# The state rows of a selective scan in another order: entry before batch, instead of batch before entry

## The chip, the cores and the metric

The kernel runs on one core of a Trainium2 chip, in float32. The metric is the device time of one execution in microseconds (us); several runs of the kernel before stand below with their median.

## What is computed

One transformer block for 32 sequences of 256 tokens and 128 channels: a modulated layer norm, a selective scan (Mamba style) with a state of 32 entries per channel, a gated residual, a second norm, and a mixture of eight experts (top 2) with a shared expert. What the change touches is the scan. With `xs` the convolved input, cut from the reference:

```python
A  = -exp(clip(A_log, -5, 2))              # [D, N], N = 32 entries
Bm = xs @ B_w.T + B_b                      # [batch, L, N]
Cm = xs @ C_w.T + C_b
dt = clip(softplus(xs @ dt_w.T + dt_b), 0.001, 0.2)
# for each token t:
state = clip(state * exp(dt_t[:, :, None] * A) + dt_t[:, :, None] * B_t[:, None, :] * x_t[:, :, None], -10, 10)
y_t   = einsum('bn,bdn->bd', C_t, state)
```

## The kernel before

The 256 steps are cut into 16 chunks of T = 16 steps. All 32 sequences (NB) go through a step together. The state of one step is held as 8 groups (BG) of 4 sequences (BQ): a group is a tile of 128 partitions (4 sequences times 32 entries) by 128 channels. Before the change, row `b * 32 + n` of a group is sequence b, entry n.

Work on five chunks overlaps: while chunk c is scanned, chunk c + 2 is normed, chunk c + 1 is prepared (projection, convolution, dt, B, C), chunk c - 1 is finished (gate, output projection, second norm, router) and chunk c - 2 goes through the experts. Each engine has one program, written out in order for the 20 values of c; within one, k = 0 to 15 counts the scan steps, and the tables `UP_AT`, `DECAYS_AT`, `EXP_TABLE_AT` and `WORK` say at which k the work of the other stages stands. Engines meet by semaphores alone, and every engine works strictly in its own order.

What happens in one scan step, and where:

- ScalarE (ACT) has made the decays exp(dt * A) before: `decays`, line 535, one ACTIVATE for each entry n and half chunk, 256 values a partition (8 steps of 32 sequences), with the entry's `neg_a` column as the scale. There are 64 a chunk. 32 of them, the first half of the next chunk, stand in one run between the expert activations (`gelu`, line 544) of k = 8 and of k = 11. 19 stand at the turn of the chunk (k = 15, 0 and 1), 13 at k = 5 and 6.
- TensorE (PE) turns each group's 128x128 block of decays into PSUM (`turn_decays`, line 930). VectorE (DVE) multiplies by the old state (line 720). TensorE adds dt * x * B (`add_inputs`, line 950) with `b_rows` as one operand: B spread over 32 rows with a mask by GpSimd (POOL, `b_half`, line 381, two of 128x1024 for each half chunk). DVE clips into `state` (line 729), and TensorE sums over the entries with `c_diag` (`read_out`, line 969).
- `c_diag` is made for half a chunk at a time: TensorE computes C into the PSUM tile `work` (uses `c0` and `c1`, line 992), and DVE adds the bias and multiplies by `group_mask` (`c_diagonal`, line 701), writing 4 adjacent values of every 32.
- Between the steps of the scan TensorE runs the experts: `up` (line 1044) into the two PSUM tiles `up_ps`, which ACT empties by `gelu`, and `down` (line 1031) into `work`, which DVE empties (line 744) and POOL adds up (line 489). `up` of the next expert waits until `gelu` has read `up_ps`. `up` number 6 and 7 stand at k = 11 and 12.

The tile in which ACT writes the decays, and the line that reads it:

```python
decay = sb("decay", [P, TOK, N])           # TOK = 512 (step, sequence) pairs
nc.scalar.activation(decay[:, tokens, n], dt[:, tokens], ACT.Exp, scale=neg_a[:, n:n + 1])
nc.tensor.matmul(scan_ps[...], decay[:, at:at + BQ, :].rearrange("p b n -> p (b n)"), ident[:, :], is_transpose=True)
```

Of the kernel before, what the change touches and what calls it, by code (L numbers as in the profile page):

```python
# [26 lines left out]
ALU = mybir.AluOpType  # L27
ACT = mybir.ActivationFunctionType

NB, L, D, N, K = 32, 256, 128, 32, 4  # L30
F, E, MOD = 256, 8, 6
P = 128
T = 16
TOK = T * NB
NT = TOK // P
SPT = P // NB
CH = L // T
BQ = P // N
BG = NB // BQ
HT = T // 2  # L40
# [3 lines left out]
ROWS = 32  # L44
# [75 lines left out]
def adaln_block(nc, x, in_w, in_b, conv_w, conv_b, a_log, b_w, b_b, c_w, c_b, dt_w, dt_b, out_w, out_b,  # L120
                ln_g, ln_beta, wg, wu, wd, c_t, wmod, out):
    ctx = ExitStack()
    with ctx:
        def sb(name, shape, dt=F32):
            return ctx.enter_context(nc.sbuf_tensor(name, shape, dt))

        def ps(name, shape):
            return ctx.enter_context(nc.psum_tensor(name, shape, F32))
# [5 lines left out]
        in_w_sb = sb("in_w_sb", [P, 2 * D])  # L134
        dt_w_sb = sb("dt_w_sb", [P, D])
        b_w_sb = sb("b_w_sb", [P, N])
        c_w_sb = sb("c_w_sb", [P, N])
        out_w_sb = sb("out_w_sb", [P, D])
        wg_sb = sb("wg_sb", [P, E])
        wu_sb = sb("wu_sb", [P, EX, F])  # L140
# [5 lines left out]
        neg_a = sb("neg_a", [P, N])  # L146
        c_b_col = sb("c_b_col", [P, 1])
# [4 lines left out]
        ident = sb("ident", [P, P])  # L152
# [8 lines left out]
        row_mask = sb("row_mask", [P, ROWS])  # L161
        group_mask = sb("group_mask", [P, BQ])
# [17 lines left out]
        xs = sb("xs", [P, TOK])  # L180
        z_act = sb("z_act", [P, 2, TOK])
        dt_raw = sb("dt_raw", [P, TOK])
        dt = sb("dt", [P, TOK])
# [1 line left out]
        scratch = sb("scratch", [P, TOK])  # L185
        dtx_tok = sb("dtx_tok", [P, NT, D])
        b_tok = sb("b_tok", [P, NT, N])
        b_rows = sb("b_rows", [P, NT, ROWS, N])


        c_diag = sb("c_diag", [P, T * BG, NB])
        decay = sb("decay", [P, TOK, N])

        state = sb("state", [P, 2, BG * D])

# [34 lines left out]
        work = ps("work", [P, TOK])  # L230
# [5 lines left out]
        diag_set = sem("diag_set")  # L236
# [3 lines left out]
        set_up = sem("set_up")  # L240
# [23 lines left out]
        decay_made = [sem("decay_made0"), sem("decay_made1")]  # L264
# [43 lines left out]
        def rows(t):  # L308
            return slice(t * NB, (t + 1) * NB)
# [40 lines left out]
        def _(pool):  # L350
# [24 lines left out]
            def b_half(half, q):  # L375

                pool.wait_ge(b_kept, q + 1)
                if not isinstance(q, int) or q >= 1:
                    pool.wait_ge(added, HALVES * (T * (q - 1) + HT * (half + 1)))
                for j in (2 * half, 2 * half + 1):  # L380
                    last = nc.gpsimd.tensor_tensor(b_rows[:, j, :, :],  # L381
                                                   b_tok[:, j, :].unsqueeze(1).broadcast_to([P, ROWS, N]),
                                                   row_mask[:, :].unsqueeze(2).broadcast_to([P, ROWS, N]), ALU.mult)
                last.then_inc(rows_done[half], 1)

            def body(c):
# [119 lines left out]
        def _(act):  # L506
# [20 lines left out]
            def decays(half, q, n0, n1):  # L527

                if n0 == 0:
                    act.wait_ge(dt_done, q + 1)  # L530
                    if not isinstance(q, int) or q >= 1:
                        act.wait_ge(decay_turned, HALVES * (T * (q - 1) + HT * (half + 1)))
                for n in range(n0, n1):
                    tokens = slice(half * HT * NB, (half + 1) * HT * NB)
                    nc.scalar.activation(decay[:, tokens, n], dt[:, tokens], ACT.Exp, scale=neg_a[:, n:n + 1]).then_inc(decay_made[half], 1)  # L535

            def gelu(e, q):
                for f in range(FT):
# [92 lines left out]
        def _(dve):  # L631
# [1 line left out]
            dve.wait_ge(params_in, 16 * len(params))  # L633
            nc.vector.tensor_scalar(neg_a[:, :], neg_a[:, :], -5.0, 2.0, ALU.max, ALU.min).then_inc(set_up, 1)
            nc.vector.memset(edge[:, 0, :], 1.0).then_inc(set_up, 1)
            nc.vector.memset(group_mask[:, :], 0.0).then_inc(set_up, 1)
            dve.wait_ge(set_up, 4)
            nc.vector.memset(edge[:, 0, CH - 1:CH], 0.0).then_inc(set_up, 1)
            for i in range(BQ):
                nc.vector.memset(group_mask[i * N:(i + 1) * N, i:i + 1], 1.0).then_inc(set_up, 1)  # L640
            nc.vector.memset(eps_t[:, :], EPS).then_inc(set_up, 1)
            nc.vector.memset(minus_half[:, :], -0.5).then_inc(set_up, 1)
            nc.vector.memset(zero_t[:, :], 0.0).then_inc(set_up, 1)
# [1 line left out]
            nc.vector.memset(state[:, 1, :], 0.0).then_inc(set_up, 1)  # L645
            for e in range(E):
                nc.vector.memset(iota_e[:, 0, e:e + 1], float(e)).then_inc(set_up, 1)
            n = 4 + 1 + BQ + 5 + E
            dve.wait_ge(a_exp, 1)
            nc.vector.tensor_scalar(neg_a[:, :], neg_a[:, :], -1.0, None, ALU.mult).then_inc(set_up, 1)  # L650
            n += 1
# [47 lines left out]
            def c_diagonal(half):  # L699

                nc.vector.scalar_tensor_tensor(
                    out=c_diag[:, half * HT * BG:(half + 1) * HT * BG, 0:BQ],
                    in0=work[:, 0:HT * BG].unsqueeze(2).broadcast_to([P, HT * BG, BQ]), scalar=c_b_col[:, 0:1],
                    in1=group_mask[:, :].unsqueeze(1).broadcast_to([P, HT * BG, BQ]),
                    op0=ALU.add, op1=ALU.mult).then_inc(work_read, 1)

# [196 lines left out]
        def _(pe):  # L903
# [16 lines left out]
            def turn_decays(k, q):  # L920

                n = T * q + k
                if k % HT == 0:
                    pe.wait_ge(decay_made[k // HT], N * (q + 1))
                for i in range(HALVES):
                    if not isinstance(q, int) or n >= 1:
                        pe.wait_ge(state_done, HALVES * (n - 1) + i + 1)
                    for g in range(i * HG, (i + 1) * HG):
                        at = place_of(k, g)
                        last = nc.tensor.matmul(scan_ps[:, g // 2, g % 2 * D:(g % 2 + 1) * D],  # L930
                                                decay[:, at:at + BQ, :].rearrange("p b n -> p (b n)"), ident[:, :],
                                                start=(g % 2 == 0), stop=True, is_transpose=True, skip_group_check=True)
                    last.then_inc(decay_turned, 1)

            def add_inputs(k, q):

                n = T * q + k
                if k == 0:
                    pe.wait_ge(work_read, work_count("dtx0", q - 1))
                    pe.wait_ge(rows_done[0], q + 1)  # L940
                if k == HT:
                    pe.wait_ge(work_read, work_count("dtx1", q))
                    pe.wait_ge(rows_done[1], q + 1)
                j = k // SPT
                for i in range(HALVES):
                    pe.wait_ge(decayed, HALVES * n + i + 1)
                    for g in [*range(i * HG, (i + 1) * HG, 2), *range(i * HG + 1, (i + 1) * HG, 2)]:
                        strip = slice(g // 2 * ROWS, (g // 2 + 1) * ROWS)
                        at = k % SPT * BG + g % 2 * BQ
                        last = nc.tensor.matmul(scan_ps[:, g // 2, g % 2 * D:(g % 2 + 1) * D],  # L950
                                                b_rows[strip, j, at:at + BQ, :].rearrange("p b n -> p (b n)"),
                                                dtx_tok[strip, j, :], start=False, stop=True, skip_group_check=True)
                    last.then_inc(added, 1)

# [24 lines left out]
            def use(name, c):  # L979

                free_work(name, c)
                if name in ("dtx0", "dtx1"):
                    q = c + 1 if name == "dtx0" else c
                    pe.wait_ge(dtx_done, q + 1)
                    last = turn(lambda j: dtx[:, j * P:(j + 1) * P], (2 * int(name[-1]), 2 * int(name[-1]) + 1))
                elif name in ("c0", "c1"):
                    q = c + 1 if name == "c0" else c
                    pe.wait_ge(xs_done, q + 1)
                    half = int(name[-1]) * TOK // 2
                    rows_in = xs[:, half:half + TOK // 2].rearrange("p (g b) -> p g b", b=BQ)  # L990
                    for i in range(BQ):
                        last = nc.tensor.matmul(work[rows(i), 0:HT * BG], c_w_sb[:, :], rows_in[:, :, i], start=True, stop=True)
                elif name == "turn":
                    pe.wait_ge(h_done, c + 3)
                    last = turn(lambda j: h[:, j, :], range(NT))
                elif name == "turn_next":
                    last = turn(lambda j: h[:, j, :], [NT])
                elif name == "xc":
                    last = nc.tensor.matmul(work[:, :], in_w_sb[:, 0:D], h_t[:, 0:TOK], start=True, stop=True)
                elif name == "xc_next":  # L1000
                    last = nc.tensor.matmul(work[:, 0:NB], in_w_sb[:, 0:D], h_t[:, TOK:], start=True, stop=True)
                elif name == "z":
                    last = nc.tensor.matmul(work[:, :], in_w_sb[:, D:], h_t[:, 0:TOK], start=True, stop=True)
                elif name == "dt":
                    pe.wait_ge(xs_done, c + 2)
                    last = nc.tensor.matmul(work[:, :], dt_w_sb[:, :], xs[:, :], start=True, stop=True)  # L1006
                elif name == "b":
                    for j in range(NT):
                        last = nc.tensor.matmul(work[:, j * N:(j + 1) * N], xs[:, j * P:(j + 1) * P], b_w_sb[:, :],
                                                start=True, stop=True)  # L1010
                elif name == "turn_y":
                    pe.wait_ge(y_kept, c)
                    last = turn(lambda j: y_tok[:, j, :], range(NT))
                elif name == "proj":
                    for j in range(NT):
                        last = nc.tensor.matmul(work[:, j * D:(j + 1) * D], yz[:, j * P:(j + 1) * P], out_w_sb[:, :],  # L1016
                                                start=True, stop=True)
                elif name == "turn2":
                    pe.wait_ge(h2_step, 2 * c)
                    last = turn(lambda j: h2[:, j, :], range(NT))  # L1020
                elif name == "logits":
                    for j in range(NT):
                        last = nc.tensor.matmul(work[:, j * E:(j + 1) * E], h2_t[:, j * P:(j + 1) * P], wg_sb[:, :],  # L1023
                                                start=True, stop=True)
# [97 lines left out]
```

## Time and profile before

| | us |
|---|---|
| median of 3 runs | 1489.48 (1487.82 to 1490.13) |
| profiled execution, its own time | 1491.29 |
| profiled execution, its span | 1489.4 |
| busy in the span: PE / DVE / ACT / POOL | 1340.8 / 981.9 / 937.2 / 724.1 |

The span runs from the first to the last instruction of the profiled execution, and all times of rows are counted from its start. "Busy" is the time in which at least one instruction of an engine ran. A granted clock of 1.00 is the full speed of TensorE (2.4 GHz), 0.50 half of it.

### The profile page before, as it was taken

The numbers are of one execution on the slowest core, as the hardware profiler recorded it, in microseconds if no ns is written. First come the engines' busy times: TensorE is split into PE (matmuls) and PEld (weight loads), VectorE is DVE, ScalarE is ACT, GpSimd is POOL, SyncE is SP. The second block draws the span as 40 slices with busy tenths as digits, with TensorE's granted clock in tenths as the row PEclk, the third lists the DMA queues.
The fourth block names the chain that finished last, engine by engine and source line by source line (L and its number), as shares of the span: only waits on it lengthen the run. The fifth ranks groups of instructions, "written<-read, shape, count | busy, mean of one in ns | idle before, by whom it ended". The sixth has DMA issues, their size and how long they took to land.

```text
span 1489.4 us, 35298 instructions
## 1 busy us (share of the span) xinstructions
PE 1340.8 (90%) x14164; PEld 991.2 (67%) x14164; DVE 981.9 (66%) x2376; ACT 937.2 (63%) x1667; POOL 724.1 (49%) x619
## 2 busy tenths in 40 slices
PE   2388799999999999999999999999999999999987
PEld 0266667677676767767676776767676676777655
DVE  3377867576667757676776767677576667767541
ACT  1885677565767756576675657677565767753331
POOL 2534435636365563636556363645636365532363
PEclk7599999999999999999999999999999999999999
DMA  3000000000000000000000000000000000000000
GB/s 105 15 1 9 10 7 9 16 9 16 1 13 12 9 16 8 15 3 12 13 9 16 9 16 2 16 9 9 16 9 16 2 8 9 9 9 9 8 7 8
DMA packets 31460, 18.46 MB, mean 12 GB/s; under 512 B 4929, under 2 KB 30913, under 8 KB 31041
## 3 DMA queue, kind: packets, MB, share of 16 engines
q1 hardware_dynamic: 30000, 15.58, 3.8%
q8 instruction: 112, 1.84, 0.5%
q10 hardware_dynamic: 1296, 0.63, 0.2%
q14 instruction: 52, 0.42, 0.1%
HBM read 12.00 MB, written 4.19 MB: 11 GB/s over the span
## 4 chain that ended last, share of the span: by engine, by line
PE 60%; ACT 30%; DVE 4%; issue 4%; POOL 1%; DMA 0%; ACTq 0%; POOLq 0%; DVEq 0%
ACT decay L535 22%; PE up_ps L1044 16%; PE work L1031 13%; PE scan_ps L930 10%; PE scan_ps L950 8%; PE y_ps L969 5%; PE work L976 2%; ACT L544 2%; DVE state L729 1%; PE work L1006 1%; ACT hid L544 1%; ACT L522 1%; PE work L1016 1%; ACT L622 1%; PE work L1023 1%
## 5 line engine op out<-in xcount | busy, mean ns | idle before, releaser
L535 ACT ACTIVATE decay<-dt,neg_a 128x256 f32<-128x256 f32 x1024 | 537.8, 713 | 0.6 <-DVE dt L813 0.2
L720 DVE TENSOR_TENSOR scan_ps<-scan_ps,state 128x512 f32<-128x512 f32 x512 | 332.8, 693 | 171.8 <-PE scan_ps L930 169.7
L489 POOL TENSOR_TENSOR acc<-acc,scaled 128x512 f32<-128x512 f32 x128 | 163.3, 1276 | 502.8 <-DVE scaled L744 499.4
L729 DVE TENSOR_SCALAR state<-scan_ps 128x512 f32<-128x512 f32 x512 | 329.8, 686 | 81.4 <-PE scan_ps L950 79.5
L544 ACT ACTIVATE hid<-up_ps 128x512 f32<-128x512 f32 x288 | 167.4, 596 | 340.4 <-PE up_ps L1044 340.0
L1044 PE MATMUL up_ps<-h_t,wu_sb 128*128 128x512 f32 x576 | 295.8, 639 | 37.3 <-ACT hid L544 37.3
L930 PEld LDWEIGHTS scan_ps<-ident,decay 128*128 128x128 f32 x2048 | 244.5, 148 | 109.2 <-issue 59.3
L930 PE MATMUL scan_ps<-ident,decay 128*128 128x128 f32 x2048 | 298.3, 288 | 19.8 <-ACT decay L535 13.3
L1031 PE MATMUL work<-wd_sb,hid 128*128 128x128 f32 x2304 | 284.8, 277 | 4.6 <-DVE scaled L744 3.9
L1031 PEld LDWEIGHTS work<-wd_sb,hid 128*128 128x128 f32 x2304 | 272.4, 193 | 12.2 <-issue 5.5
L950 PE MATMUL scan_ps<-dtx_tok,b_rows 32*128 32x128 f32 x4096 | 232.6, 297 | 20.7 <-DVE scan_ps L720 20.3
L950 PEld LDWEIGHTS scan_ps<-dtx_tok,b_rows 32*128 32x128 f32 x4096 | 181.2, 186 | 90.6 <-DVE scan_ps L720 55.5
L1044 PEld LDWEIGHTS up_ps<-h_t,wu_sb 128*128 128x128 f32 x576 | 104.1, 202 | 127.5 <-issue 73.5
L744 DVE TENSOR_TENSOR scaled<-work,cw 128x512 f32<-128x512 f32 x128 | 88.5, 691 | 138.0 <-PE work L1031 138.0
L969 PE MATMUL y_ps<-state,c_diag 128*32 128x128 f32 x4096 | 166.4, 280 | 13.7 <-ACT y_tok L574 13.7
L969 PEld LDWEIGHTS y_ps<-state,c_diag 128*32 128x32 f32 x4096 | 97.1, 109 | 45.0 <-DVE state L729 16.0
L381 POOL TENSOR_TENSOR b_rows<-b_tok,row_mask 128x1024 f32<-128x1024 f32 x64 | 121.2, 1917 | 4.8 <-PE scan_ps L950 4.8
L522 ACT ACT_TABLE_LOAD x51 | 65.4, 1283 | 6.6 <-DVE gate_beta L676 5.7
L446 POOL TENSOR_TENSOR cv<-cv,scratch 128x512 f32<-128x512 f32 x48 | 61.2, 1274 | 3.8
L594 ACT ACTIVATE h_t<-work 128x512 f32<-128x512 f32 x16 | 9.6, 598 | 79.1 <-PE work L976 79.1
L441 POOL TENSOR_TENSOR scratch<-xc,conv_w_sb 128x512 f32<-128x512 f32 x48 | 50.0, 1042 | 17.3 <-DVE xc L784 15.9
L544 ACT ACT_TABLE_LOAD x43 | 55.2, 1283 | 1.1 <-PE work L1031 0.4
(119 smaller groups left out, 1018.1 us busy)
## 6 DMA issues: line engine op xcount, KB each, us to landing
x_in<-in_x SPq DMA_DIRECT2D x64, 64.0 KB, 2.0
x_res<-in_x SPq DMA_DIRECT2D x64, 64.0 KB, 2.0
out_y<-acc SPq DMA_DIRECT2D x64, 64.0 KB, 1.8
wu_sb<-in_wu SPq DMA_DIRECT2D x1, 1152.0 KB, 7.5
wd_sb<-in_wd SPq DMA_DIRECT2D x1, 1152.0 KB, 9.8
hid<-in_wmod ACTq DMA_DIRECT2D x1, 384.0 KB, 5.0
x_in<-in_x SPq DMA_DIRECT2D x16, 16.0 KB, 1.8
in_w_sb<-in_in_w SPq DMA_DIRECT2D x1, 128.0 KB, 2.3
```

Of the source, the lines that this page charges most:

```text
L381: last = nc.gpsimd.tensor_tensor(b_rows[:, j, :, :], b_tok[:, j, :].unsqueeze(1).broadcast_to([P, ROWS, N]), row_mask[:, :].unsqueeze(2).b ...
L489: nc.gpsimd.tensor_tensor(acc[:, :, :], acc[:, :, :], scaled[:, e % 2, :].rearrange("p (j d) -> p j d", j=NT), ALU.add).then_inc(acc_step, 1)
L535: nc.scalar.activation(decay[:, tokens, n], dt[:, tokens], ACT.Exp, scale=neg_a[:, n:n + 1]).then_inc(decay_made[half], 1)
L544: nc.scalar.activation(hid[:, e % HBUF, f, :], up_ps[f][:, :], ACT.Gelu).then_inc(gelu_done[f], 1)
L720: nc.vector.tensor_tensor(half_of(i), half_of(i), rows_of_state(k + 1, i), ALU.mult).then_inc(decayed, 1)
L729: nc.vector.tensor_scalar(rows_of_state(k, i), half_of(i), -CLIP, CLIP, ALU.max, ALU.min).then_inc(state_done, 1)
L744: nc.vector.tensor_tensor(scaled[:, e % 2, :].rearrange("p (j d) -> p j d", d=D), work[:, :].rearrange("p (j d) -> p j d", d=D), cw[:, :, ...
L930: last = nc.tensor.matmul(scan_ps[:, g // 2, g % 2 * D:(g % 2 + 1) * D], decay[:, at:at + BQ, :].rearrange("p b n -> p (b n)"), ident[:, : ...
L950: last = nc.tensor.matmul(scan_ps[:, g // 2, g % 2 * D:(g % 2 + 1) * D], b_rows[strip, j, at:at + BQ, :].rearrange("p b n -> p (b n)"), dt ...
L969: last = nc.tensor.matmul(y_ps[rows(tile), k // SPT, :], blocks[:, at:at + NB], state[:, k % 2, g * D:(g + 1) * D], start=(place == 0), st ...
L1031: last = nc.tensor.matmul(work[:, j * D:(j + 1) * D], hid[:, e % HBUF, f, j * P:(j + 1) * P], wd_sb[:, e, f, :], start=(f == 0), stop=(f = ...
L1044: nc.tensor.matmul(up_ps[f][:, :], wu_sb[:, e, f * P:(f + 1) * P], h2_t[:, :], start=True, stop=True)\
```

## The change

A row of a group is now `n * 4 + b`: entry first, sequence inside. The decays of the four sequences of a group lie side by side in `decay`, so that each ACTIVATE writes 64 runs of 4 adjacent values instead of 256 values that lie 32 values apart. `b_rows`, `group_mask`, the C weights and the C bias follow the new order. The C weights are laid out four times on the host (each column repeated), so that one matmul of 128 output rows and 256 columns takes the place of four matmuls of 32 output rows and 64 columns each. `group_mask` is made by a reduction over `row_mask` in place of five memsets. The same numbers are computed.

```diff
-        c_w_sb = sb("c_w_sb", [P, N])
+        c_w_sb = sb("c_w_sb", [P, N * BQ])
-        b_rows = sb("b_rows", [P, NT, ROWS, N])
+        b_rows = sb("b_rows", [P, NT, ROWS // BQ, N, BQ])
-        decay = sb("decay", [P, TOK, N])
+        decay = sb("decay", [P, TOK // BQ, N, BQ])
...
-                    last = nc.gpsimd.tensor_tensor(b_rows[:, j, :, :],
-                                                   b_tok[:, j, :].unsqueeze(1).broadcast_to([P, ROWS, N]),
-                                                   row_mask[:, :].unsqueeze(2).broadcast_to([P, ROWS, N]), ALU.mult)
+                    last = nc.gpsimd.tensor_tensor(
+                        b_rows[:, j, :, :, :],
+                        b_tok[:, j, :].unsqueeze(1).unsqueeze(3).broadcast_to([P, ROWS // BQ, N, BQ]),
+                        row_mask[:, :].rearrange("p (a b) -> p a b", b=BQ).unsqueeze(2).broadcast_to([P, ROWS // BQ, N, BQ]),
+                        ALU.mult)
...
-                    nc.scalar.activation(decay[:, tokens, n], dt[:, tokens], ACT.Exp, scale=neg_a[:, n:n + 1]).then_inc(decay_made[half], 1)
+                    groups = slice(half * HT * BG, (half + 1) * HT * BG)
+                    nc.scalar.activation(decay[:, groups, n, :], dt[:, tokens].rearrange("p (g b) -> p g b", b=BQ), ACT.Exp,
+                                         scale=neg_a[:, n:n + 1]).then_inc(decay_made[half], 1)
...
-            nc.vector.memset(group_mask[:, :], 0.0).then_inc(set_up, 1)
+            dve.wait_ge(diag_set, P // ROWS + 1)
+            nc.vector.tensor_reduce(group_mask[:, :], row_mask[:, :].rearrange("p (a b) -> p b a", b=BQ),
+                                    mybir.AxisListType.X, ALU.add).then_inc(set_up, 1)
-            for i in range(BQ):
-                nc.vector.memset(group_mask[i * N:(i + 1) * N, i:i + 1], 1.0).then_inc(set_up, 1)
...
-                    in0=work[:, 0:HT * BG].unsqueeze(2).broadcast_to([P, HT * BG, BQ]), scalar=c_b_col[:, 0:1],
+                    in0=work[:, 0:HT * NB].rearrange("p (g b) -> p g b", b=BQ), scalar=c_b_col[:, 0:1],
...
-                                                decay[:, at:at + BQ, :].rearrange("p b n -> p (b n)"), ident[:, :],
+                                                decay[:, at // BQ, :, :].rearrange("p n b -> p (n b)"), ident[:, :],
...
-                                                b_rows[strip, j, at:at + BQ, :].rearrange("p b n -> p (b n)"),
+                                                b_rows[strip, j, at // BQ, :, :].rearrange("p n b -> p (n b)"),
...
-                    rows_in = xs[:, half:half + TOK // 2].rearrange("p (g b) -> p g b", b=BQ)
-                    for i in range(BQ):
-                        last = nc.tensor.matmul(work[rows(i), 0:HT * BG], c_w_sb[:, :], rows_in[:, :, i], start=True, stop=True)
+                    last = nc.tensor.matmul(work[:, 0:TOK // 2], c_w_sb[:, :], xs[:, half:half + TOK // 2],
+                                            start=True, stop=True)
...
-        "c_w": g["attn_C_w"].T,
-        "c_b": np.tile(g["attn_C_b"], BQ).reshape(P, 1),
+        "c_w": np.repeat(g["attn_C_w"].T, BQ, axis=1),
+        "c_b": np.repeat(g["attn_C_b"], BQ).reshape(P, 1),
```

## Rows read from the trace of the kernel before

**Rows 1.** The page: busy time of each engine, share of the span, instructions.

```profile
PE 1340.8 (90%) x14164; PEld 991.2 (67%) x14164; DVE 981.9 (66%) x2376; ACT 937.2 (63%) x1667; POOL 724.1 (49%) x619
```

**Rows 2.** The page: the chain that ended last, by line.

```profile
ACT decay L535 22%; PE up_ps L1044 16%; PE work L1031 13%; PE scan_ps L930 10%; PE scan_ps L950 8%; PE y_ps L969 5%; PE work L976 2%; ACT L544 2%; DVE state L729 1%; PE work L1006 1%; ACT hid L544 1%; ACT L522 1%; PE work L1016 1%; ACT L622 1%; PE work L1023 1%
```

**Rows 3.** PE's waits from 126 to 1310 us: total us, times, longest.

```profile
PE up_ps L1044 <- ACT hid L544: 34.4, 19, 2.2
PE y_ps L969 <- ACT y_tok L574: 13.7, 14, 1.0
```

**Rows 4.** ACT in order of time, parts of one chunk: start, us, what.

```profile
738.83 1.28 ACT L622 ACTIVATE xs<-cv,conv_b_sb 128x128 f32<-128x128 f32 x4
...
764.87 16.41 ACT L535 ACTIVATE decay<-dt,neg_a 128x256 f32<-128x256 f32 x32
...
782.60 1.08 ACT L544 ACTIVATE hid<-up_ps 128x512 f32<-128x512 f32 x2
```

**Rows 5.** PE in order of time, same chunk; in brackets idle time and its releaser.

```profile
738.40 1.13 PE L1003 MATMUL work<-h_t,in_w_sb 128*128 128x512 f32 x2
739.37 1.04 PE L930 MATMUL scan_ps<-ident,decay 128*128 128x128 f32 x8
...
775.60 0.41 PE L992 MATMUL work<-xs,c_w_sb 128*32 128x64 f32 x8
775.98 1.25 PE L930 MATMUL scan_ps<-ident,decay 128*128 128x128 f32 x8
777.07 1.88 PE L1044 MATMUL up_ps<-h_t,wu_sb 128*128 128x512 f32 x4
...
780.60 0.44 PE L976 MATMUL work<-ident,dtx 128*128 128x128 f32 x2
783.25 1.98 PE L1044 MATMUL up_ps<-h_t,wu_sb 128*128 128x512 f32 x4 [2.21 <-ACT hid L544]
```

**Rows 6.** Windows: stretch, length, busy PE PEld DVE ACT POOL, PE's granted clock.

```profile
542.26:629.51 87.25, 82.95 (x887) 61.94 (x887) 60.60 (x147) 58.37 (x104) 45.16 (x39) 0.96 0.04 11
716.33:801.90 85.57, 81.30 (x887) 60.61 (x887) 60.50 (x147) 58.35 (x104) 45.15 (x39) 0.98 0.04 11
```

**Rows 7.** Windows, same columns, around a wait and around a chunk's start.

```profile
692.54:695.95 3.41, 1.31 (x26) 0.75 (x22) 2.23 (x6) 3.38 (x7) 1.11 (x1) 1.00 0.00 0
695.95:699.36 3.41, 3.31 (x4) 1.41 (x5) 0.00 (x0) 1.41 (x4) 1.43 (x2) 0.50 0.02 5
...
719.85:723.25 3.40, 2.07 (x34) 1.45 (x32) 3.02 (x9) 3.40 (x8) 3.40 (x3) 1.00 0.08 18
723.25:726.67 3.42, 3.42 (x15) 2.65 (x12) 2.14 (x11) 3.42 (x10) 3.26 (x4) 0.50 0.03 7
```

**Rows 8.** Groups by line and shape: out<-in, count, busy us, mean ns, idle before.

```profile
L535 ACT ACTIVATE decay<-dt,neg_a 128x256 f32<-128x256 f32 x1024 | 537.8, 713 | 0.6 <-DVE dt L813 0.2
...
L381 POOL TENSOR_TENSOR b_rows<-b_tok,row_mask 128x1024 f32<-128x1024 f32 x64 | 121.2, 1917 | 4.8 <-PE scan_ps L950 4.8
L744 DVE TENSOR_TENSOR scaled<-work,cw 128x512 f32<-128x512 f32 x128 | 88.5, 691 | 138.0 <-PE work L1031 138.0
...
L622 ACT ACTIVATE xs<-cv,conv_b_sb 128x128 f32<-128x128 f32 x64 | 20.4, 390 | 6.5 <-POOL cv L446 6.3
...
L701 DVE SCALAR_TENSOR_TENSOR c_diag<-work,c_b_col,group_mask 128x256 f32<-128x256 f32 x32 | 15.3, 479 | 12.2 <-PE work L992 12.1
...
L606 ACT ACTIVATE dt_raw<-dt_raw 128x512 f32<-128x512 f32 x16 | 10.0, 623 | 1.6 <-DVE dt_raw L766 1.6
```

**Rows 9.** Weight loads of PE in order of time, at a chunk's start.

```profile
722.65 0.41 PEld L969 LDWEIGHTS y_ps<-state,c_diag 128*32 128x32 f32 x16 [1.14 <-DVE state L729]
```

**Rows 10.** POOL and DVE in order of time, around the spreading of B.

```profile
771.79 1.30 POOL L489 TENSOR_TENSOR acc<-acc,scaled 128x512 f32<-128x512 f32 x1
...
774.58 0.69 DVE L744 TENSOR_TENSOR scaled<-work,cw 128x512 f32<-128x512 f32 x1 [1.07 <-PE work L1031]
```

**Rows 11.** PE in order of time, before the first scan step of all.

```profile
63.90 1.97 PE L930 MATMUL scan_ps<-ident,decay 128*128 128x128 f32 x8 [13.31 <-ACT decay L535]
```

More of the change, by code:

```diff
@@ L647, in _ @@
                 nc.vector.memset(iota_e[:, 0, e:e + 1], float(e)).then_inc(set_up, 1)
-            n = 4 + 1 + BQ + 5 + E
+            n = 4 + 1 + 5 + E
             dve.wait_ge(a_exp, 1)
```

## The prediction

> **What bounds the kernel.** I read the busy times first [rows 1]: PE has work in 90% of the span, ACT in 63%, so ACT seems to have room. The chain of work that ended last says something else [rows 2]: 22% of the span runs through the decays on ACT. The two agree once one sees where PE stands still. The list of PE's waits [rows 3] names ACT twice: `up` (line 1044) waits for `gelu` 34.4 us in 19 places, `read_out` waits for `y_tok` 13.7 us in 14. The orders of time of ACT and PE for one chunk [rows 4, 5] show the first: 32 decays run without a break from 764.87 to 781.28, only then comes `gelu` number 6, and `up` number 7, which PE could start at 781.04 (end of the group that starts at 780.60), starts at 783.25. The reader is to see two parallel paths from k = 8 to k = 12, of which ACT's is 2.2 us the longer one. By the same list taken wait by wait, 13 chunks have this wait (28.4 us together) and six have a second one of 1.0 us (6.0 us), where `gelu` 0 follows the 19 decays at the turn of the chunk.
>
> A wait costs more than its length. The stretches of [rows 7] show PE at full clock up to 695.95, mostly idle in the wait (busy 1.31 us of 3.41), and then granted 0.50, the lower of the two levels (1.2 GHz), up to 699.36. 12 of the 13 waits are followed by such a dip. What it costs stands in two chunks with the same waits and the same dip at their start, one with this dip and one without [rows 6]: 87.25 - 85.57 = 1.68 us. The start of a chunk has a dip too in seven chunks (723.25 to 726.67, behind two short waits).
>
> **ACT's decays.** One ACTIVATE of 256 values takes 713 ns [rows 8], and 32 take 16.41 us [rows 4], so one starts (16.41 - 0.71) / 31 = 506 ns after the other. Exp itself isn't that slow: line 606 is an Exp from SBUF to SBUF of 512 adjacent values in 623 ns. Nor is the column operand: line 622 has one as well and needs 390 ns for 128 values. What sets line 535 apart is that each value lands 128 bytes from the last. It takes 2.8 ns a value, line 606 at most 623 / 512 = 1.2 ns.
>
> No row shows ACT writing runs of four. Bounds: at worst nothing changes (506 ns); at best runs of four cost what adjacent values cost. For that price I take line 622, also with a column operand: four of 128 values take 1.28 us [rows 4], so one starts (1.28 - 0.39) / 3 = 297 ns after the other, and 128 values more, at between 0.61 ns (lines 606 and 622 against each other, (623 - 390) / 384) and 1.2 ns a value, make 375 to 451 ns. I take 0.84 ns and so 404: the nearest evidence on 16-byte runs is DVE's `c_diag` write, 256 values in runs of four in 479 ns, below the 691 ns that DVE takes for 512 adjacent values [rows 8], so the runs are not paid like single values there. The Trainium skill, "SBUF — State Buffer", section Specifications (TRN2), has a rule for just this: SBUF has 16-byte lines, full rate needs at least two hits a line, each crossing to a new line pays. By it the old write has one hit a line and the new one four, so the full rate comes back and the sum is the one below; without it the sum would stay open between the two bounds.
>
> So a decay is 102 ns cheaper, a run of 32 is 3.3 us shorter. This is more than the 2.2 us wait needs: it is gone from 2.2 / 32 = 69 ns on (437 ns apart). `gelu` 6 then follows `up` 6 directly, which PE starts at 777.07; with its first half done about 778, a table load of 1.28 us if that still has to come, and 0.6 us for the ACTIVATE, it is ready about 780, a microsecond ahead of 781.04. Next late there is nothing that waits on ACT: PE goes on with its own queue, so the gain is the wait itself. Terms:
> - 13 waits for `gelu` 6: -28.4 us.
> - 12 dips behind them: 12 x 1.65 = -19.8 us (1.68 less a little for PE work that waits on DVE).
> - six waits for `gelu` 0: 19 x 0.102 = 1.9 us earlier against 1.0 us: -6.0 us.
> - the first run of 32 decays, before any scan step, in front of which PE idles 13.31 us [rows 11]: -3.3 us; two short waits of the first chunk behind 17 decays: -0.8 us.
> - the 13.7 us on `y_tok`: nine decays earlier make it 0.9 us earlier, but PE's weight load there is released by DVE's clip [rows 9], which ends at the same time. So about 0.1 us each: -1.5 us. The start of a chunk stays bound by the PE-DVE ping-pong, and I leave its seven dips as they are.
>
> **The C matmul.** Before: eight instructions of 64 columns, from 775.60 to the next line's 775.98, 0.38 us [rows 5]. After: two of 256 columns through a full 128x128 array. Two of 512 (line 1003) take 739.37 - 738.40 = 0.97 us, of which 0.11 us is the first weight load, so two of 256 take 0.43 + 0.11 = 0.54 us. +0.16 to +0.17 us on PE, which is the bound, 32 times: +5.4 us. The Trainium skill's "TensorEngine Tiling (Array Packing)", Theoretical Speedup, speaks against this edit: four 128x32 tiles can work in parallel, up to four times as fast, and the change gives them up. By it alone the old eight would take about 0.11 us and the edit would cost 32 x 0.43 = 13.8 us, and the whole would come to some 1444 us; the trace has 0.38 us for the old eight, so most of that packing was not being had.
>
> **B's spreading on POOL.** 1024 values in 1917 ns, one operand repeated along its inner run [rows 8]. The new shape still repeats one operand, but in runs of four. Bounds: 1.92 us as now, or the price of two full operands, 1.30 us for 512 (line 489), so 2.6 us. I take the upper one, and it is hidden: two stand in a row, +1.3 us, and the `acc` addition behind them ends at 773.09 while DVE's read that needs it starts at 774.58 [rows 10], released by PE; 1.49 us of cover. The pair of the other half chunk has k = 0 to 8 before it is wanted. If the cover were gone, POOL's surplus would pass to DVE's line 744, which stands before the clip of step 11, and from there to PE.
>
> **The rest.** Transposes, `add_inputs` and `read_out` read as many adjacent values as before; `c_diag` still writes runs of four: 0. `group_mask` as a reduction in place of five memsets, and 48 KB more of C weights among loads that end with a 384 KB one: before the first step, +0.3 us.
>
> **Sum.** -28.4 - 19.8 - 6.0 - 3.3 - 0.8 - 1.5 + 5.4 + 0.3 = -54.1 us. Span 1489.4 to 1435.3; the profiled execution's own 1491.29 to 1437.2; it is 1.8 us above the median of the runs, which goes to 1435.4.
>
> **Rivals.**
> - *The clock doesn't come back*: the wait goes, but dips come in other places instead, since the start of each chunk keeps its short waits. For: the dip at 723.25 [rows 7], behind waits that ACT's decays don't set. Against: 12 of the 13 waits for `gelu` 6 have a dip right behind them. Without the 19.8 us: 1455. Chance 0.15.
> - *Runs of four are only half as good* (455 ns): the run of 32 gets 1.6 us shorter, 0.6 us of the wait stays, the six others go. 13 x 0.6 = 8 us back, some of the dips too (up to 20), and 1.7 us at the start: 1445 to 1465. Chance 0.08.
> - *The write step isn't what costs*, ACT stays at 506 ns: only +5.4 + 0.3 is left, 1495. For: no row has ACT with this write; against: lines 606 and 622. Chance 0.05.
> - *The other side through POOL*: runs of four break its inner loop. Beyond 1.49 us for the pair DVE's line 744 stalls and with it the scan; the gain of 54 us over some 14 chunks, 3.9 us each, is used up at 5.4 us for the pair, 4.6 us an instruction. At three times the price (5.75 us each) the pair is 7.7 us longer, 6.2 us a chunk come through: 14 x 6.2 - 54 = +33 us, 1522. For: nothing but that the shape is new. Chance 0.03.
>
> **How the numbers follow.** My forecast, 1435.4, has the remaining 0.69; its own range is 1423 (decays 375 ns apart, 1 us more at the start, and the seven dips at chunk starts gone, 7 x 1.65) to 1447 (these dips in all 14 steady chunks, +11.6). The range for 8 in 10 reaches on to the clock rival and into the half-good one: 1420 to 1460, leaving out some 0.14. Differences under 0.2% (3 us) are what a measurement can't tell from none here. Faster: 0.69 + 0.15 + 0.08 = 0.92, less a little for what I overlook, 0.91; same 0.03 (a mix in which the C matmul eats a small gain); slower 0.06 (the third and fourth rivals less what they share).
>
> **What would show it.** In the profile after: line 535 near 490 ns and the run of 32 near 13 us; no wait of `up` number 7 on `gelu`, and no granted clock of 0.50 behind it; steady chunks of 82 to 84 us; line 992 with 64 instructions, about 0.54 us to the next line; line 381 between 1.9 and 2.6 us and no new wait of line 744 on POOL; ACT's busy time down by about 100 us, PE's by the dips. Wrong would be: line 535 at 713 ns; or line 535 short and the wait moved into a DVE or POOL wait at k = 11 to 13; or as many stretches at 0.50 as before.

## The result: 84.6 us faster, where 54.1 had been forecast

The changed kernel takes 1405.2 us (median of 4 runs, 1402.48 to 1408.36) against 1489.81 us of the kernel before (4 runs, 1487.82 to 1490.16): a ratio of 0.9435, 95% interval 0.941 to 0.9461. The forecast was 1435.4 us, its range 1420 to 1460. The direction was right, and so was the mechanism behind the forecast gain; 30 us of the gain were missed, and the time lies below the range.

The profile after. First the page: busy time of each engine, then the chain that ended last by line (lines have moved by 2 to 4, so decays are L538, `up` L1047).

```profile
PE 1311.9 (93%) x13972; PEld 980.2 (70%) x13972; DVE 980.3 (70%) x2372; ACT 825.3 (59%) x1667; POOL 723.0 (51%) x619
...
PE work L1034 19%; PE up_ps L1047 18%; PE scan_ps L934 15%; PE scan_ps L954 15%; PE y_ps L973 9%; PE work L980 3%; DVE state L733 2%; DVE scan_ps L724 2%; ACT decay L538 1%; PE work L1009 1%; PE work L1019 1%; ACT L626 1%; PE work L1002 1%; PE work L1026 1%; PE work L1012 1%
```

ACT lost 112 us of busy time against [rows 1], and the decays fell from 22% of the chain [rows 2] to 1%. The chain is now PE nearly throughout. The list of PE's waits from 126 to 1310 us (a stretch that holds all steady chunks before, and now some of the end too):

```profile
PE scan_ps L954 <- DVE scan_ps L724: 13.4, 25, 1.6
PE scan_ps L934 <- DVE state L733: 3.9, 20, 0.2
PE work L1009 <- ACT z_act L586: 3.3, 13, 0.4
PE y_ps L973 <- ACT y_tok L578: 1.0, 2, 0.6
```

Both waits of [rows 3] have left it: `up` on `gelu` is gone from 34.4 us, and `read_out` on `y_tok` has 1.0 us of 13.7. ACT in one chunk, in order of time, its start and the run of 32:

```profile
594.69 0.60 ACT L598 ACTIVATE h_t<-work 128x512 f32<-128x512 f32 x1 [4.44 <-PE work L980]
595.19 3.69 ACT L538 ACTIVATE decay<-dt,neg_a 128x256 f32<-128x256 f32 x9
598.78 0.67 ACT L568 ACTIVATE xc<-work,in_b_sb 128x512 f32<-128x512 f32 x1
599.35 0.58 ACT L578 ACTIVATE y_tok<-y_ps 128x512 f32<-128x512 f32 x1
...
640.67 12.89 ACT L538 ACTIVATE decay<-dt,neg_a 128x256 f32<-128x256 f32 x32
653.58 1.28 ACT L548 ACT_TABLE_LOAD   x1
654.87 1.08 ACT L548 ACTIVATE hid<-up_ps 128x512 f32<-128x512 f32 x2
```

32 decays take 12.89 us in place of 16.41 [rows 4]: (12.89 - 0.50) / 31 = 400 ns from one to the next (forecast 404). PE in the same chunk:

```profile
598.74 1.31 PE L954 MATMUL scan_ps<-dtx_tok,b_rows 32*128 32x128 f32 x16 [0.35 <-DVE scan_ps L724]
600.07 0.64 PE L973 MATMUL y_ps<-state,c_diag 128*32 128x128 f32 x16
...
650.94 0.65 PE L973 MATMUL y_ps<-state,c_diag 128*32 128x128 f32 x16
651.51 0.70 PE L994 MATMUL work<-xs,c_w_sb 128*128 128x256 f32 x2
652.05 1.04 PE L934 MATMUL scan_ps<-ident,decay 128*128 128x128 f32 x8
652.92 1.88 PE L1047 MATMUL up_ps<-h_t,wu_sb 128*128 128x512 f32 x4
...
656.43 0.44 PE L980 MATMUL work<-ident,dtx 128*128 128x128 f32 x2
656.70 1.88 PE L1047 MATMUL up_ps<-h_t,wu_sb 128*128 128x512 f32 x4
658.42 1.04 PE L934 MATMUL scan_ps<-ident,decay 128*128 128x128 f32 x8
```

`up` number 7 follows at once (656.70), 0.27 us behind the group ahead of it where it was 783.25 - 780.60 = 2.65 [rows 5]. The window of this chunk (columns as in [rows 6]), and the groups of the three operations with a new shape:

```profile
594.85:675.43 80.58, 79.62 (x876) 59.84 (x877) 60.34 (x147) 51.38 (x105) 45.07 (x39) 1.00 0.04 12
```
```profile
L538 ACT ACTIVATE decay<-dt,neg_a 128x256 f32<-128x256 f32 x1024 | 418.5, 496 | 2.8 <-DVE dt L817 2.4
...
L381 POOL TENSOR_TENSOR b_rows<-b_tok,row_mask 128x1024 f32<-128x1024 f32 x64 | 121.0, 1915 | 4.8 <-PE scan_ps L954 4.8
...
L994 PE MATMUL work<-xs,c_w_sb 128*128 128x256 f32 x64 | 21.3, 415 | 0.5 <-DVEq L827 0.4
```

A steady chunk takes 80.58 us with PE at a granted clock of 1.00 throughout; before it took 85.57 to 87.25 [rows 6]. No stretch at 0.50 is left between 200 and 1310 us, where the kernel before has 19 (12 behind `gelu` 6, seven at chunk starts). POOL's spreading of B didn't change at all (1915 against 1917 ns).

### The profile page after: what moved, and what is told of

Read it like the earlier page. It is cut to its first block, busy times and chain, and to the rows that moved or that the text cites. A ratio compares the mean times of both kernels' runs of the same rounds, so it can differ in the third digit from the quotient of the medians.

```text
span 1405.1 us, 34910 instructions
## 1 busy us (share of the span) xinstructions
PE 1311.9 (93%) x13972; PEld 980.2 (70%) x13972; DVE 980.3 (70%) x2372; ACT 825.3 (59%) x1667; POOL 723.0 (51%) x619
## 4 chain that ended last, share of the span: by engine, by line
PE 85%; DVE 6%; ACT 5%; issue 2%; POOL 1%; DMA 0%; ACTq 0%; DVEq 0%; POOLq 0%
PE work L1034 19%; PE up_ps L1047 18%; PE scan_ps L934 15%; PE scan_ps L954 15%; PE y_ps L973 9%; PE work L980 3%; DVE state L733 2%; DVE scan_ps L724 2%; ACT decay L538 1%; PE work L1009 1%; PE work L1019 1%; ACT L626 1%; PE work L1002 1%; PE work L1026 1%; PE work L1012 1%
## 5 line engine op out<-in xcount | busy, mean ns | idle before, releaser
L538 ACT ACTIVATE decay<-dt,neg_a 128x256 f32<-128x256 f32 x1024 | 418.5, 496 | 2.8 <-DVE dt L817 2.4
L934 PEld LDWEIGHTS scan_ps<-ident,decay 128*128 128x128 f32 x2048 | 236.5, 144 | 96.4 <-issue 55.0
L934 PE MATMUL scan_ps<-ident,decay 128*128 128x128 f32 x2048 | 284.6, 280 | 16.2 <-ACT decay L538 10.4
L1047 PE MATMUL up_ps<-h_t,wu_sb 128*128 128x512 f32 x576 | 277.8, 606 | 2.9 <-ACT hid L548 2.9
L1034 PEld LDWEIGHTS work<-wd_sb,hid 128*128 128x128 f32 x2304 | 269.5, 192 | 12.2 <-issue 5.5
L1047 PEld LDWEIGHTS up_ps<-h_t,wu_sb 128*128 128x128 f32 x576 | 98.5, 191 | 83.2 <-issue 70.8
L381 POOL TENSOR_TENSOR b_rows<-b_tok,row_mask 128x1024 f32<-128x1024 f32 x64 | 121.0, 1915 | 4.8 <-PE scan_ps L954 4.8
L372 POOL TENSOR_TENSOR rstd<-ve,minus_half 128x4 f32<-128x4 f32 (+1 forms) x48 | 51.4, 1070 | 3.7
```

Source lines behind the costliest of these rows:

```text
L381: last = nc.gpsimd.tensor_tensor(b_rows[:, j, :, :, :], b_tok[:, j, :].unsqueeze(1).unsqueeze(3).broadcast_to([P, ROWS // BQ, N, BQ]), row ...
L538: nc.scalar.activation(decay[:, groups, n, :], dt[:, tokens].rearrange("p (g b) -> p g b", b=BQ), ACT.Exp, scale=neg_a[:, n:n + 1]).then_i ...
L1034: last = nc.tensor.matmul(work[:, j * D:(j + 1) * D], hid[:, e % HBUF, f, j * P:(j + 1) * P], wd_sb[:, e, f, :], start=(f == 0), stop=(f = ...
L1047: nc.tensor.matmul(up_ps[f][:, :], wu_sb[:, e, f * P:(f + 1) * P], h2_t[:, :], start=True, stop=True)\
```

## The experiments

The diffs below are cut to what changes, and `decay[...]` in them stands for the whole tile. Two theories were put against each other first. A: the width of ACT's runs is all of the gain. B: a good part comes from the other parts of the change.

**undo_write**: the changed kernel, its decays again written one by one (into the same bytes, so the decays stand in permuted places).

```diff
-  decay[:, groups, n, :], dt[:, tokens].rearrange("p (g b) -> p g b", b=BQ)
+  decay[...].rearrange("p g n b -> p (g n b)").rearrange("p (t n) -> p t n", n=N)[:, tokens, n], dt[:, tokens]
```

> The changed kernel, in which only ACT's decay write is put back to single values 128 bytes apart (over the same bytes, so the decays stand in permuted places and the numbers are not the reference's); row order, C matmul, masks stay changed. Theory A (the width of ACT's runs is all of the gain, through the waits for gelu 6, gelu 0 and y_tok and the dips of the clock behind them; the rest costs about 0.15 us a chunk): decays 506 ns apart again, chunks of 86.9 + 0.15 us, time 1488 to 1496. Theory B (a good part of the 84 us comes from the other parts, row order and one C matmul in place of four): time clearly below 1489, 1440 to 1470.

Measured: 1491.72 us, 1.0004 of the kernel before (0.998 to 1.0027). The group of the decays, and PE's waits for `gelu` and `y_tok` from 126 to 1310 us:

```profile
L538 ACT ACTIVATE decay<-dt,neg_a 128x256 f32<-128x256 f32 x1024 | 537.1, 710 | 0.6 <-DVE dt L817 0.3
```
```profile
PE up_ps L1047 <- ACT hid L548: 33.7, 19, 2.2
PE y_ps L973 <- ACT y_tok L578: 13.5, 14, 1.0
```

**only_write**: the kernel before with this one edit (the decays again in permuted places).

```diff
-  decay[:, tokens, n], dt[:, tokens]
+  decay[...].rearrange("p t n -> p (t n)").rearrange("p (g n b) -> p g n b", n=N, b=BQ)[:, groups, n, :],
+  dt[:, tokens].rearrange("p (g b) -> p g b", b=BQ)
```

> The kernel before, in which only ACT's decay write is changed to runs of four adjacent values (over the same bytes, so the decays stand in permuted places and the numbers are not the reference's). Theory A: decays about 400 ns apart, no wait for gelu 6, gelu 0 or y_tok, no granted clock of 0.50 between 200 and 1300 us; time that of the changed kernel less some 2 us for the C matmul, 1398 to 1408. Theory B: only part of the gain, 1430 to 1475.

Measured: 1405.32 us, 0.9433 of before (0.9411 to 0.9455), the same as the whole change. Its decays:

```profile
L536 ACT ACTIVATE decay<-dt,neg_a 128x256 f32<-128x256 f32 x1024 | 418.6, 496 | 2.8 <-DVE dt L815 2.4
```

One thing came otherwise than theory A had it: there is a stretch at 0.50 between 200 and 1300 us, from 1257.60 to 1261.01, behind a wait of 1.27 us of `add_inputs` for DVE. The changed kernel has the same wait at 1260.84 and no dip behind it.

Undone alone, the write takes everything back; done alone, it gives everything. Theory B has fallen. The row order is what makes this write possible with right numbers, and costs nothing that can be measured.

**c_small**: the changed kernel with C computed in the old shape (it fills a quarter of the columns that DVE reads).

```diff
-  last = nc.tensor.matmul(work[:, 0:TOK // 2], c_w_sb[:, :], xs[:, half:half + TOK // 2], start=True, stop=True)
+  for i in range(BQ):
+      last = nc.tensor.matmul(work[rows(i), 0:HT * BG], c_w_sb[:, rows(i)], rows_in[:, :, i], start=True, stop=True)
```

> The changed kernel with the C matmul in the old shape, four of 32 output rows and 64 columns in place of one of 128 and 256 (it fills a quarter of the tile that DVE reads, so C is wrong). By the prediction's price (0.17 us each, 32 times) it is 5.4 us faster than the changed kernel, about 1400. By the orders of time after (0.15 us a chunk, since the wait of the next group for DVE's clip hides part and one change of shape falls away) it is about 2 us faster, 1403, which is within the scatter; PE from the group after C to the next but one then tells: 0.35 and 0.38 us for C, and the transposes behind c0 back at 1.09 from 0.87 us.

Measured: 1406.74 us (1404.67 to 1409.25), not told apart from the changed kernel; by turns of the chunk, one takes 80.55 us here and 80.58 there. PE around `c0`:

```profile
649.78 0.64 PE L973 MATMUL y_ps<-state,c_diag 128*32 128x128 f32 x16
650.25 0.41 PE L996 MATMUL work<-xs,c_w_sb 128*32 128x64 f32 x8
650.62 1.25 PE L934 MATMUL scan_ps<-ident,decay 128*128 128x128 f32 x8
651.71 1.88 PE L1048 MATMUL up_ps<-h_t,wu_sb 128*128 128x512 f32 x4
```

From `read_out` to `up`: 1.93 us here, 652.92 - 650.94 = 1.98 us in the changed kernel. The new matmul takes 0.54 in place of 0.37 us and begins 0.10 us later (0.57 behind `read_out`, where the old shape, the same as that of `read_out`, begins at 0.47). But the transposes behind it give back 0.22 us, 0.87 in place of 1.09: they need DVE's clip, and come too early for it when C is short. At `c1`, from `up` to `add_inputs`, it is 1.72 + 0.53 against 1.81 + 0.35 us, +0.09, lost again four groups on in the wait for `z_act` (0.25 us in the changed kernel, 0.33 here).

**half0_runs4** and **half1_runs4** split the gain by place: in the kernel before, only the decays of one half of each chunk are written in runs of four, the first half (the run of 32 ahead of `gelu` 6) or the second (the 19 at the turn of the chunk, and 13 at k = 5 and 6). Those decays stand in permuted places. The diff is that of half0_runs4; half1_runs4 has `half == 1`.

```diff
+  flat = decay[...].rearrange("p t n -> p (t n)").rearrange("p (g n b) -> p g n b", n=N, b=BQ)[:, groups, n, :]
+  out, src = (flat, dt[:, tokens].rearrange("p (g b) -> p g b", b=BQ)) if half == 0 else (decay[:, tokens, n], dt[:, tokens])
```

> The kernel before, in which only the decays of each chunk's first half (the run of 32 between gelu 5 and gelu 6) are written in runs of four (same bytes, so those decays stand in permuted places); the 19 at the turn of the chunk and the 13 at k = 5 and 6 stay single values. By the terms of the prediction this carries 28.4 + 19.8 + 3.3 = 51.5 us, 1438. By the account of the orders of time after (2.37 us a wait, 1.7 us a dip, 13 and 12 of them, and 3.5 at the start) 55 us, 1435. If the shorter chunks bring the dips at chunk starts in other numbers, 10 us more or less.

> The kernel before, in which only the decays of each chunk's second half (19 at the turn of the chunk, 13 at k = 5 and 6) are written in runs of four. By the terms of the prediction this carries 6.0 + 1.5 + 0.8 = 8.3 us, 1482. By the account of the orders of time after (0.95 us for y_tok in 14 chunks, 1.2 us for gelu 0 in six, 1.5 us for the dip at the start in seven) some 31 us, 1459.

Measured: 1436.03 us (ratio 0.9643, 0.9609 to 0.9677) and 1453.99 us (0.9756, 0.9733 to 0.9779), 53.7 and 35.8 us under the kernel before beside them (1489.75). PE's waits for `gelu` and `y_tok` from 126 to 1310 us, of half0_runs4 and then of half1_runs4:

```profile
PE y_ps L972 <- ACT y_tok L577: 13.7, 14, 1.0
PE up_ps L1047 <- ACT hid L547: 9.0, 9, 1.0
```
```profile
PE up_ps L1047 <- ACT hid L547: 28.4, 13, 2.2
```

The first half takes away the waits of 2.2 us and no other, the second half `y_tok` and the waits of 1.0 us and no other. The prediction had 51.5 us in the first half and was right; it had 8.3 us in the second, which brings 35.8. These 27.5 us are most of what it missed. The two add up to 89.5, 5 us more than both together, because some dips go with either half: half1_runs4 has a dip behind nine of its 13 waits for `gelu` 6, where the kernel before has 12, and half0_runs4 has four dips at chunk starts in place of seven (and nine waits for `gelu` 0 in place of six).

**ytok_first** tests the step of the prediction that stood behind the 8.3: that `y_tok` is worth nothing because PE waits for DVE's clip at the same time. It is the kernel before with four decays moved from ahead of `y_tok` to behind it.

```diff
-DECAYS_AT = [(15, 1, 1, 0, 9), (0, 1, 0, 9, 17), ...
+DECAYS_AT = [(15, 1, 1, 0, 5), (0, 1, 0, 5, 17), ...
```

> The kernel before with 5 of the 19 decays at the turn of the chunk ahead of y_tok in place of 9, the other four behind it. The prediction's step (read_out at the chunk's start is bound by DVE's clip, y_tok ends at the same time): the first read_out still starts 6.3 us after the turn of the chunk, nothing changes, 1487 to 1491. Theory A (it waits for y_tok alone, not for the clip of the step in progress): read_out starts about 1 us earlier, ahead of that clip's end, and the dips at chunk starts go; but gelu 0 stands behind the same 19 decays, so up number 1 now waits for it in every chunk and most of it is lost again: 1482 to 1489.

Measured: 1508.88 us, 1.4% slower: 1.0136 of before (1.0108 to 1.0164). Neither theory had that. PE at the turn of a chunk (ACT's `h_t`, L594, starts at 285.10), with DVE's clip of the step in progress as the last line:

```profile
289.15 1.31 PE L950 MATMUL scan_ps<-dtx_tok,b_rows 32*128 32x128 f32 x16 [0.36 <-DVE scan_ps L720]
290.39 0.64 PE L969 MATMUL y_ps<-state,c_diag 128*32 128x128 f32 x16
...
295.53 0.41 PE L1001 MATMUL work<-h_t,in_w_sb 128*128 128x32 f32 x2 [0.24 <-ACT h_t L568]
295.78 1.07 PE L930 MATMUL scan_ps<-ident,decay 128*128 128x128 f32 x8
298.63 3.65 PE L1044 MATMUL up_ps<-h_t,wu_sb 128*128 128x512 f32 x4 [1.78 <-ACT hid L544]
```
```profile
289.91 1.29 DVE L729 TENSOR_SCALAR state<-scan_ps 128x512 f32<-128x512 f32 x2 [0.22 <-PE scan_ps L950]
```

`read_out` starts at 290.39, 5.29 us behind `h_t`, while the clip ends at 291.20: it doesn't wait for this clip. So the wait for `y_tok` was real, and here it is gone. But `gelu` 0 stands behind the same 19 decays as before, and the time passes to it: 1.78 us of wait, and right behind it PE falls to the lower level. The window of that stretch and of the chunk:

```profile
298.60:302.00 3.40, 3.37 (x4) 1.40 (x5) 0.00 (x0) 1.06 (x2) 1.16 (x2) 0.50 0.00 0
285.05:373.56 88.51, 83.18 (x886) 60.69 (x886) 60.46 (x147) 58.37 (x104) 45.12 (x39) 0.96 0.04 11
```

This chunk has one dip there and one behind `gelu` 6, and takes 88.51 us. `up` 1 waits 1.8 us in all 13 steady chunks now; in six of them a dip stands behind the wait, and these take 88.5 to 88.6 us, the others 85.2 to 88.0. So PE is not at the lower level for longer than before (17 dips here, two of them twice as long, against 19; 65 us both). What differs is what the dips come with: in the kernel before a steady chunk has either the dip at its start (seven, 1.65 us each) or the wait of 1.0 us for `gelu` 0 (six), never both; here the dip comes on top of the whole wait. The twelve chunks from turn to turn account for 8.4 of the 15.4 us by which the span grew (1504.8 against 1489.4), 4.1 us stand ahead of them and 2.9 behind; why the start got longer was not tried. In this try, changing places in ACT's queue only moved the wait; making the queue shorter took it away.

**runs2** and **runs8** ask how wide the runs must be: the changed kernel with ACT writing runs of two, and of eight, over the same bytes (the decays in permuted places).

```diff
-  decay[:, groups, n, :], dt[:, tokens].rearrange("p (g b) -> p g b", b=BQ)
+  decay[...].rearrange("p g n b -> p (g n b)").rearrange("p (a n r) -> p a n r", n=N, r=2)[:, half * HT * NB // 2:(half + 1) * HT * NB // 2, n, :],
+  dt[:, tokens].rearrange("p (a r) -> p a r", r=2)
```

> The changed kernel with ACT writing runs of two adjacent values in place of four. By the rule of at least two hits a line, runs of two are at full rate: 400 ns apart as runs of four, 1405. Rival, a price for each crossing to another line (256 for single values, 128 for runs of two, 64 for four): 400 + 106 x 64 / 192 = 435 ns apart; the run of 32 is 1.1 us longer, which just fits before gelu 6, y_tok comes 0.3 us late: 1408 to 1425 with the dips this may bring.

> The changed kernel with ACT writing runs of eight adjacent values in place of four. If runs of four are at full rate, or a price hangs on each 16-byte line: 400 ns apart, 1405, nothing changes. If each jump between runs costs: 32 fewer jumps at 106 / 192 ns, 382 ns apart, the time still 1403 to 1406, since no wait on ACT is left.

Measured: 1406.95 us (ratio 0.9437, 0.9416 to 0.9458) and 1406.84 us (0.9435, 0.9409 to 0.9462). The decays of runs2 and of runs8, and the run of 32 in a chunk of each:

```profile
L538 ACT ACTIVATE decay<-dt,neg_a 128x256 f32<-128x256 f32 x1024 | 421.0, 505 | 2.7 <-DVE dt L818 2.4
638.59 12.96 ACT L538 ACTIVATE decay<-dt,neg_a 128x256 f32<-128x256 f32 x32
```
```profile
L538 ACT ACTIVATE decay<-dt,neg_a 128x256 f32<-128x256 f32 x1024 | 418.6, 495 | 2.8 <-DVE dt L818 2.4
640.00 12.88 ACT L538 ACTIVATE decay<-dt,neg_a 128x256 f32<-128x256 f32 x32
```

402 ns apart in runs of two, 400 in runs of four, 400 in runs of eight, 506 one by one. It is a step between one and two, not a slope over the lines or the jumps: the rivals' 435 ns for runs of two and 382 ns for runs of eight did not come. The Trainium skill, "SBUF — State Buffer", Specifications (TRN2), states that at least two hits to a 16-byte line are needed for the full rate. For ACT's writes the step from 506 to 402 ns between one hit and two agrees; the price for each crossing to a new line, which the prediction took from the same row, hardly shows (runs of two cross twice as many lines as runs of four, 402 against 400 ns). How wide a line is, no run here shows.

## Why the prediction fell short, step by step

The chunk tells it best. With the group starts on PE laid beside each other, the chunk from 629.51 before and that from 594.69 after differ by 6.3 us, and the stretches that carry it are these (the dip at the chunk's start is from the chunk of 716.33, which has one; all of these are differences of group starts):

| step of the prediction | forecast | in one chunk | over the run |
|---|---|---|---|
| 13 waits for `gelu` 6 | -28.4 | 2.64 to 0.27 us: -2.37 | -30.8 |
| 12 dips behind them | -19.8 | 3.45 to 1.72 us: -1.73 | -20.8 |
| six waits for `gelu` 0 | -6.0 | 2.28 to 1.05 us: -1.23 | -7.4 |
| `y_tok`, 14 waits | -1.5 | 2.28 to 1.33 us: -0.95 | -13.3 |
| seven dips at chunk starts | 0 | -0.11 - 0.82 - 0.72 = -1.65 | -11.6 |
| C matmul | +5.4 | 80.58 - 80.55 = +0.03 | +0.4 |
| before the first wait for `y_tok` | -3.8 | | 123.75 - 126.26 = -2.5 |
| sum | -54.1 | | -86.0 |

The last column is an estimate, the third times the count; the span fell by 1489.4 - 1405.1 = 84.3 us, so the estimate is 1.7 us too high.

- **Right**: the price of a write in runs of four (404 forecast, 400 measured), the waits for `gelu` 6 and 0, the dip behind the first of them, and that nothing new waits for POOL or DVE. POOL's price was taken too high (2.6 us an instruction, 1.92 measured), which changed nothing, since it was hidden either way. half0_runs4 gives this part by itself, 53.7 us for 51.5.
- **The step that failed** is "PE's weight load there is released by DVE's clip [rows 9], which ends at the same time". It was read from one bracket, and so `y_tok` was put at only 1.5 us. The first `read_out` of a chunk waits, by the program, for the state of the step before, for C and for `y_tok`. The clip that ended then belongs to the step in progress; this `read_out` reads the state before it, which DVE had already multiplied for the step in progress. The row of the weight load named a clip that the load had no need of. PE's own row for the matmul behind that load named `y_tok`, as [rows 3] did, and `y_tok` ended later (722.54) than the clip (722.44); PE, DVE and ACT before:

```profile
722.68 0.65 PE L969 MATMUL y_ps<-state,c_diag 128*32 128x128 f32 x16 [0.98 <-ACT y_tok L574]
721.15 1.29 DVE L729 TENSOR_SCALAR state<-scan_ps 128x512 f32<-128x512 f32 x2 [0.22 <-PE scan_ps L950]
721.96 0.58 ACT L574 ACTIVATE y_tok<-y_ps 128x512 f32<-128x512 f32 x1
```

In the changed kernel the same `read_out` starts at 600.07, straight behind `add_inputs`, 0.7 us ahead of the end of the clip then running:

```profile
599.50 1.29 DVE L733 TENSOR_SCALAR state<-scan_ps 128x512 f32<-128x512 f32 x2 [0.22 <-PE scan_ps L954]
```

- **What followed from it**: with the start of the chunk taken as bound by PE and DVE, its seven dips were left as they were, and the steady chunk was put at 82 to 84 us where it takes 80.58. The dips stood behind the two short waits there, and with the one for `y_tok` gone all seven are gone, in half1_runs4 too, whose chunks keep the wait for `gelu` 6. Together 13.3 + 11.6 = 24.9, and 24.9 - 1.5 = 23.4 us of the 30 missed. The prediction's own range allowed for the dips to go (1423), not for the wait.
- **Mis-sized**: the C matmul, +5.4 us. 0.17 us a use was right for the instruction itself (0.54 against 0.37), but what stands behind it on PE was waiting for something else anyway, and a steady chunk is only 0.03 us longer. About 5 us.
- **The rivals**: of the four none came. The dips did not move to other places; the first rival counted on the chunk's start to keep them, and the start lost its wait for `y_tok` too. In the section on the C matmul the prediction cites the Trainium skill's "TensorEngine Tiling (Array Packing)", Theoretical Speedup, by which four small tiles are up to four times as fast; here the small matmuls take 0.37 us for 0.54, 1.5 times as fast, and c_small is not faster as a whole.

That the steady chunks' dips need the waits is shown as far as kernels with waits of 1.8 us or more have dips behind most of them (before 12 of 13, undo_write 11 of 13, half1_runs4 nine of 13, ytok_first 17 of 26), and no steady chunk without a wait for `gelu` or `y_tok` has one (only_write, runs2, runs8, the changed kernel). A wait does not settle it alone: the wait of 1.27 us for DVE behind the last steady chunk has a dip behind it in only_write, runs2, c_small and half0_runs4, and none in the changed kernel and runs8. Why seven chunk starts had a dip before and the others not was not tried.

## What to carry to other kernels

When one engine's column-wise writes land a value to a line, look for a row order in which at least two neighbours of the destination come from one instruction; on ACT this was worth 106 ns in 506, without touching the work itself. An engine at 63% can still set the end when its work stands in long runs ahead of what PE waits for; count the waits behind each run and the dips behind the waits, as one sum. And take a wait's cause from the program's own wait list, with the profile as the check: the releaser that a row names is inferred, and here the row of a weight load named a clip that was not needed.

## What the runs showed of the hardware that was not expected

- Runs of two values (8 bytes) are already as good as longer ones for ACT's writes into SBUF: 402 ns for 256 values against 506 one by one, and 400 in runs of four or eight.
- The same 19 decays in another order made the kernel 1.4% slower without more time at the lower granted clock in its steady chunks (65 us both): a dip behind a wait of 1.8 us comes on top of it (88.5 us a chunk against 86.7 with the wait alone), while in the kernel before a chunk with the dip at its start had no wait for `gelu` 0.
- The same wait of 1.27 us at the same place of the program has a dip to 0.50 behind it in some kernels (only_write, at 1257.60) and none in others (the changed kernel, at 1260.84).
- Eight matmuls of 64 columns in four column groups take 0.35 to 0.38 us, and two of 256 columns that fill the array 0.53 to 0.54 us; a group whose shape differs from that of the group ahead of it starts about 0.10 us later than one that keeps it, in either direction (behind `read_out` 0.57 for the full shape against 0.47, behind `up` 1.81 for the small shape against 1.72).
